# Making two VectorE blocks in one instruction, in a ring of three double slots

**Profiler page.** One profiled execution on the slowest core, in us unless ns is written; L12 is line 12 of the kernel. 1 busy time (PEld: TensorE's weight loads), 2 busy tenths in 40 slices (PEclk: granted clock), 3 DMA queues, 4 the chain that ended last, 5 costly groups with the idle time before them and its releaser, 6 DMA issues.

```text
span 1257.6 us, 14606 instructions
## 1 busy us (share of the span) xinstructions
PE 1130.5 (90%) x5376; PEld 418.3 (33%) x5376; DVE 1131.7 (90%) x572; ACT 696.6 (55%) x1221; POOL 951.8 (76%) x619
## 2 busy tenths in 40 slices
PE   0078799999999999999999999998999899998997
PEld 0023233333333333333333333333333333333234
DVE  0089799998999999999999999998999999998793
ACT  0046464755557464665566475565647565575561
POOL 7767988888887987888878788788878888736400
PEclk9999899999999999999999999999999999999998
DMA  3445426163543617254463606355281635436000
GB/s 90 144 184 187 139 85 225 29 214 104 168 160 114 211 29 236 67 186 139 130 195 86 226 18 213 112 168 158 72 248 28 211 98 185 141 118 201 1 1 1
DMA packets 64902, 167.36 MB, mean 133 GB/s; under 512 B 14304, under 2 KB 23280, under 8 KB 64832
## 3 DMA queue, kind: packets, MB, share of 16 engines
q1 hardware_dynamic: 48416, 162.20, 35.8%
q0 software_dynamic: 16384, 4.23, 6.0%
q10 hardware_dynamic: 32, 0.01, 0.0%
HBM read 157.98 MB, written 8.40 MB: 132 GB/s over the span
## 4 chain that ended last, share of the span: by engine, by line
PE 33%; DVE 29%; issue 13%; POOL 10%; ACT 6%; DMA 2%; SPq 1%; ACTq 0%; DVEq 0%; POOLq 0%
DVE z L587 27%; PE acc L383 24%; PE acc L355 5%; POOL zp L271 4%; POOL zp L283 3%; POOL looked_up L255 3%; ACT xk L479 3%; PE stage L404 2%; ACT xk_pool L487 1%; DVE zvec L597 1%; DMA x_scratch<-x_t 1%; PE acc L361 1%; ACT zs L495 1%; ACT zcross L506 0%; DMA rep<-x_scratch 0%
## 5 line engine op out<-in xcount | busy, mean ns | idle before, releaser
L587 DVE TENSOR_TENSOR z<-x_b,xk 128x2048 f32<-128x2048 f32 x471 | 1040.8, 2275 | 39.7 <-PE acc L383 39.6
L383 PE MATMUL acc<-z,w_cin 128*64 128x512 f32 x3768 | 905.3, 596 | 42.6 <-POOL zp L283 33.1
L255 POOL DMA_INDIRECT looked_up<-tbl,idx x512 | 491.5, 960 | 148.9 <-issue 142.7
L383 PEld LDWEIGHTS acc<-z,w_cin 128*64 128x64 f32 x3768 | 293.6, 137 | 621.8 <-issue 574.9
L473 ACT ACTIVATE xk<-acc 64x512 f32<-64x512 f32 x256 | 145.9, 570 | 356.0 <-DVE z L587 184.7
L479 ACT ACTIVATE xk<-acc 32x512 f32<-32x512 f32 x512 | 288.8, 564 | 95.5 <-DVE z L587 88.7
L271 POOL TENSOR_TENSOR zp<-x_b,rep 128x2048 f32<-128x2048 f32 x60 | 272.7, 4569 | 64.8 <-issue 47.4
L283 POOL TENSOR_TENSOR zp<-x_b,xk_pool 128x2048 f32<-128x2048 f32 x41 | 187.3, 4569 | 61.4 <-issue 29.4
L383 PE MATMUL acc<-zp,w_cin 128*64 128x512 f32 x328 | 157.4, 625 | 0.0
L495 ACT ACTIVATE zs<-acc 128x512 f32<-128x512 f32 x96 | 104.4, 1125 | 40.2 <-PE acc L383 31.8
L355 PE MATMUL acc<-zp,w_s 128*64 128x512 f32 x480 | 109.5, 598 | 0.0
(11 more groups left out here) (23 smaller groups left out, 197.2 us busy)
## 6 DMA issues: line engine op xcount, KB each, us to landing
x_b<-x_scratch SPq DMA_DIRECT2D x256, 512.0 KB, 6.5
rep<-x_scratch SPq DMA_DIRECT2D x32, 512.0 KB, 4.7
looked_up<-tbl,idx POOLq DMA_INDIRECT x512
x_scratch<-x_t SPq DMA_DIRECT2D x32, 256.0 KB, 2.3
w_cin<-w SPq DMA_DIRECT2D x2, 512.0 KB, 4.8
wt_s<-wt SPq DMA_DIRECT2D x1, 512.0 KB, 6.2
wt_s<-wt SPq DMA_DIRECT2D x1, 256.0 KB, 5.7
mlp_in<-dense_t SPq DMA_DIRECT2D x16, 8.0 KB, 9.2
```

The lines of the kernel that those rows point to most:

```text
L255: pool.indirect_dma_start(out=looked_up[:, g % 2, m * D:(m + 1) * D], out_offset=None, in_=tables[m], in_offset=bass.IndirectOffsetOnAxis( ...
L383: last = nc.tensor.matmul(to[H * c:H * (c + 1)], w_cin[:, layer - 1, k], block_at((s, j, c))[:, u], start=(k == 0), stop=(k == KT - 1))
L587: nc.vector.tensor_tensor(block_at((s, j, c)), x0_b[:, at, :, c], xk[:, 2 * arr + c].unsqueeze(1).to_broadcast([P, T, N]), ALU.mult,).then ...
```

**Old kernel.**

| What | Before |
|---|---|
| Median of three runs | 1260.39 us (1254.25 to 1261.22) |
| The profiled execution: time, span | 1259.34 us, 1257.6 us |
| Mean granted TensorE clock | 0.985 |
| TensorE busy | 1130.5 us, 90% of the span |
| VectorE busy | 1131.7 us, 90% |
| ScalarE busy | 696.6 us, 55% |
| GpSimd busy | 951.8 us, 76% |
| VectorE's blocks (L587): number, busy, mean of one | 471, 1040.8 us, 2275 ns |
| GpSimd's last blocks (L283): number, mean of one | 41, 4569 ns |

**Computes.**

```python
e = jnp.stack([tbl_0[ids[:, 0]], ..., tbl_31[ids[:, 31]]], axis=1)   # (2048, 32, 16)
xk, outs = e, []
for W in (W0, W1, W2):                                               # (32, 32 or 64, 64)
    xk = relu(einsum('bmd,bhd,mhk->bkd', e, xk, W))
    outs.append(sum(xk, axis=2))
h = concatenate([concatenate(outs, axis=1), dense_ctx], axis=1)      # (2048, 208)
h = maximum(h @ W_top1 + b_top1, 0)
h = maximum(h @ W_top2 + b_top2, 0)
y = h @ W_top3
```

**Change tried.** One VectorE instruction makes the blocks of both chunks, 128 x 4096; where GpSimd makes the second chunk's block, the instruction covers the first chunk alone. The ring z has three slots of two blocks each, one slot for each j whether one or two blocks are made; GpSimd's ring zp has four slots. Semaphores count j's instead of blocks.

```diff
-ZR = 7
-PR = 3
+ZR = 3
+PR = 4
...
-        z = sb("z", [P, ZR, T, N])
+        z = sb("z", [P, ZR, T, 2, N])
...
         for s in range(STEPS):
             for j in range(4):
-                for c in range(2):
-                    if not (s in POOL_STEPS and (j, c) == (3, 1)):
-                        dve_made[s, j, c] = len(dve_made) + 1
+                dve_made[s, j] = len(dve_made) + 1
...
-        dve_used = [used[b[:-1]] for b in dve_made]
+        dve_used = [used[b] for b in dve_made]
...
                 if s > 0:
                     last = (s - 1, 2 + arr, c)
-                    act.wait_ge(z_ready, dve_made[last if last in dve_made else (s - 1, arr, c)])
+                    act.wait_ge(z_ready, dve_made[s - 1, arr if last in pool_made else 2 + arr])
...
-            def room(b):
-                n = dve_made[b] - 1
+            def products(s, j):
+                i, arr = j // 2, j % 2
+                at, loads = half_of(s // 4, s % 2, i)
+                if s % 4 < 2 and arr == 0:
+                    dve.wait_ge(x0b_loaded[at], T * DMA * loads)
+                if i == 0:
+                    dve.wait_ge(xk_ready, 4 * s + 2 * arr + 2)
+                n = dve_made[s, j] - 1
                 if n >= ZR:
                     dve.wait_ge(blocks_used, dve_used[n - ZR])
-
-            def products(s, j, c):
-                if (s, j, c) not in dve_made:
-                    return
-                i, arr = j // 2, j % 2
-                at, loads = half_of(s // 4, s % 2, i)
-                if s % 4 < 2 and arr == 0 and c == 0:
-                    dve.wait_ge(x0b_loaded[at], T * DMA * loads)
-                if i == 0:
-                    dve.wait_ge(xk_ready, 4 * s + 2 * arr + c + 1)
-                room((s, j, c))
+                made = 1 if (s, j, 1) in pool_made else 2
                 nc.vector.tensor_tensor(
-                    block_at((s, j, c)), x0_b[:, at, :, c],
-                    xk[:, 2 * arr + c].unsqueeze(1).to_broadcast([P, T, N]), ALU.mult,
+                    z[:, n % ZR, :, 0:made], x0_b[:, at, :, 0:made],
+                    xk[:, 2 * arr:2 * arr + made].unsqueeze(1).to_broadcast([P, T, made, N]), ALU.mult,
                 ).then_inc(z_ready, 1)
...
                 for j in range(4):
-                    for c in range(2):
-                        products(4 * g + 2, j, c)
+                    products(4 * g + 2, j)
```

More of the change, by code:

```diff
@@ L62, in build @@
         rep = sb("rep", [P, PAIRS, 2, N])
-        z = sb("z", [P, ZR, T, N])
+        z = sb("z", [P, ZR, T, 2, N])
         zp = sb("zp", [P, PR, T, N])
         w0_s = sb("w0_s", [P, T, H])
-        w0_t = z[:, 0, 0, 0:T * H].rearrange("p (t k) -> p t k", t=T)
+        w0_t = z[:, 0, 0, 0, 0:T * H].rearrange("p (t k) -> p t k", t=T)
         w_sq = sb("w_sq", [P, CHUNKS, H])
@@ L127, in build @@
         for p in range(PAIRS):
-            for c in range(2):
-                dve_made[0, p, "l0", c] = len(dve_made) + 1
+            dve_made[0, p, "l0"] = len(dve_made) + 1
         for s in range(STEPS):
             for j in range(4):
-                for c in range(2):
-                    if not (s in POOL_STEPS and (j, c) == (3, 1)):
-                        dve_made[s, j, c] = len(dve_made) + 1
+                dve_made[s, j] = len(dve_made) + 1
         for g in range(G):
@@ L152, in build @@
                 used[g + 1, 1, "l0"] = len(used) + 1
-        dve_used = [used[b[:-1]] for b in dve_made]
+        dve_used = [used[b] for b in dve_made]
         pool_used = [used[b[:-1]] for b in pool_made]
         def block_at(b):
-            if b in dve_made:
-                return z[:, (dve_made[b] - 1) % ZR]
+            if b not in pool_made:
+                return z[:, (dve_made[b[:-1]] - 1) % ZR, :, b[-1]]
             return zp[:, (pool_made[b] - 1) % PR]
@@ L181, in load_rep @@
                 if g == 1:
-                    sp.wait_ge(z_ready, dve_made[0, p, "l0", 1])
+                    sp.wait_ge(z_ready, dve_made[0, p, "l0"])
                 elif g > 1:
@@ L195, in load_half @@
                     s, j = 4 * (n // 4) + 2 + n % 4 // 2, 2 * (n % 2) + 1
[L196 to L199, removed]
+                    sp.wait_ge(z_ready, dve_made[s, j])
+                    if (s, j, 1) in pool_made:
                         sp.wait_ge(zp_ready, pool_made[s, j, 1])
@@ L335, in blocks_ready @@
                 for b in blocks:
-                    if b in dve_made:
-                        pe.wait_ge(z_ready, dve_made[b])
+                    if b in pool_made:
+                        pe.wait_ge(zp_ready, pool_made[b])
                     else:
-                        pe.wait_ge(zp_ready, pool_made[b])
+                        pe.wait_ge(z_ready, dve_made[b[:-1]])
             def layer0(g, p):
@@ L612, in iteration @@
                 for j in range(4):
-                    for c in range(2):
-                        products(4 * g + 1, j, c)
+                    products(4 * g + 1, j)
                     if j == 2 and g > 0:
@@ L618, in iteration @@
                 for j in range(4):
-                    for c in range(2):
-                        products(4 * g + 2, j, c)
+                    products(4 * g + 2, j)
                 for j in range(4):
-                    for c in range(2):
-                        products(4 * g + 3, j, c)
+                    products(4 * g + 3, j)
                     if j == 1:
@@ L627, in iteration @@
                     for j in range(4):
-                        for c in range(2):
-                            products(4 * g + 4, j, c)
+                        products(4 * g + 4, j)
             dve.wait_ge(weights_loaded, WEIGHTS)
@@ L637, in _ @@
                 dve.wait_ge(x0b_loaded[at], T * DMA * loads)
[L638 to L642, removed]
+                nc.vector.tensor_tensor(
+                    z[:, p], x0_b[:, at], rep[:, p].unsqueeze(1).to_broadcast([P, T, 2, N]), ALU.mult,
+                ).then_inc(z_ready, 1)
             for j in range(4):
-                for c in range(2):
-                    products(0, j, c)
+                products(0, j)
             for g in range(G):
```

**Forecast.** The prediction took VectorE to bound the kernel where the change acts: 1260 - 13 (fixed cost) + 14 (waits for ScalarE's tiles) + 6 (ring) = 1267 us, range 1242 to 1288.

**Effect.** The edit cost 8.6% of the run time.

The changed kernel took 1368.95 us (median of 4 runs, 1361.91 to 1375.54) beside 1260.81 us for the kernel before: a ratio of 1.086 (95% interval 1.082 to 1.090), 108 us slower. The profiled execution has a span of 1373.7 us, 116 us longer, at a mean granted clock of 0.949 (before: 0.985).

What follows compares the result with a forecast made beforehand.

Steps and rivals of the forecast that it cites:

- the side (slower): Whole kernel: slower by over 0.5%, chance 0.45; within 0.5% had 0.28, faster by over 0.5% had 0.27.
- The two waits that the prediction named: On VectorE: +14 us waiting for ScalarE's tiles at step boundaries, and +6 us waiting for room in the ring.
- VectorE bounds the kernel: Where the change acts, VectorE's blocks run back to back, 2.198 us each from start to start, so VectorE sets the time.
- The fixed cost: On VectorE: about 0.0625 us per instruction, saved on each of 215 merged pairs, 13 us less.
- TensorE loses nothing: On TensorE: merging costs it nothing, since it waited for both chunks already.
- The first wait, ScalarE's tiles: At 32 step boundaries without a reduce: VectorE waits some 0.45 us each for ScalarE to refill tiles, +14 us.
- The ring: VectorE's ring holds three pairs, not three and a half; the third pair waits for TensorE's step before: +6 us, at most 20.
- GpSimd's fourth block: In GpSimd's ring, the added fourth block was counted as nothing.

Runs made afterwards that it cites:

- four double slots: The changed kernel with four double slots instead of three, GpSimd's ring at three, look-up descriptor memory halved, output row moved into another tile: 1300.44 us, ratio 1.033.

**Why the prediction was wrong.**

The range of 1242 to 1288 us did not hold the 1369 us; the side (slower) was right and the size was not. The two waits that the prediction named, for ScalarE's tiles and for a free slot, are the two that act; it looked for their price on VectorE, and most of it is paid by TensorE.

**The main cause.** The merged instruction for a step's last pair and the shallower ring lie one behind the other on a single path that TensorE waits for. TensorE uses a step's first pair, which frees a slot; VectorE makes the step's last pair; ScalarE refills the crossed tiles (the state's tiles that the second and fourth pair read) and, behind them in its order, writes the small MLP's hidden outputs h1 and h2; TensorE needs those before layer 0 (the first layer of the next iteration's rows) and the next step. With only that last pair made in two instructions again, and the three-slot ring kept, the kernel took 1291 us instead of 1369. With only the late release put into the kernel before (the crossed tiles refilled after the pair instead of after each block), it took 1295 us; with only one of its seven slots taken away (and a fourth block for GpSimd's ring, which changed nothing in the changed kernel), 1292. So the late release costs 36 us alone, the ring 32 to 34 alone, and both together 108.

**Why more than the sum.** For h2, in the last of an iteration's four steps (4g+3), the time from slot to tiles is one block of 2.2 us with either part alone, because the other block is made already or need not be waited for; with both it is a merged one of 4.4 us. TensorE's wait for h2 was 9.4 us in all with the late release alone, 9.9 with the ring of six single slots, and 37.0 with both: a pause of 0.7 us became one of 2.8, with the lower clock behind it (layer 0 took 5.35 us instead of 3.65). TensorE waits so 14 times.

**VectorE bounds the kernel: half true.** Its blocks ran back to back, but TensorE was as busy (90% of the span each), and the engines were tied by waits. The fixed cost fell as worked out, 0.063 us on each of 215 pairs, 13.5 us. It bought nothing: with 192 pairs merged, seven blocks' room in the ring and the early release kept, the kernel took 1259.9 us, a ratio of 1.000, and VectorE waited for TensorE 55.7 us instead of 39.6. The Trainium skill, in "Vector Engine (DVE) Microarchitecture Reference", section 5.2, gives about 75 ns of fixed cost per instruction after queue overlap, measured on integer streams. The trace here shows 63 ns for these f32 products.

**TensorE loses nothing: the step that failed.** I argued that TensorE waited for both chunks already and so could not lose by merging. That holds for the blocks (its matmuls waited 7.5 us for VectorE's blocks before and 5.7 after). It leaves out what TensorE gets from ScalarE: its waits for h1 and h2 rose from 11.3 to 63.6 us, and the three groups of matmuls that run between these waits and the next step grew by 36.9 us. With the MLP's outputs put ahead of the tiles in ScalarE's order, 53 of the 108 us came back, although a wait of 30.8 us for ScalarE's read-out of the accumulator then took the place of a part.

**The first wait, ScalarE's tiles: right on VectorE, wrong on the path.** 14 us were forecast at VectorE and 13.3 measured there. But the late release cost 36 us, which show at TensorE: 2.76 instead of 1.00 us of waiting for h1 in step 4g+2 of an odd iteration, with slower matmuls behind it.

**The ring: the term that was mis-sized most.** 6 us, 20 at most, were allowed. I looked at the third pair's wait for the step before and took it as a delay that a buffer absorbs. The binding wait was another: a step has four pairs, so three slots make its last pair wait for the same step's first. The estimate was read from a step 4g+1, where the changed kernel's last pair does not wait; in a step 4g+3 and the step 4g behind it that pair waited 5.30 and 5.41 us. Seven single slots are exactly the blocks of a step whose last block GpSimd makes (41 of 64 steps), and hold all of them while TensorE has not begun. The ring of six alone cost 34 us; in the change VectorE's wait for TensorE went from 39.6 to 165.3 us.

**GpSimd's fourth block: right.** Its ring of four blocks instead of three was counted as nothing; the changed kernel with three again took 1370 us.

**What stays open.** With the MLP's outputs early the kernel is still 4.4% slower than before, with 113 us of VectorE waiting for TensorE. The read-out of the accumulator, still behind the tiles, is one wait that keeps the path closed there; no run moved it as well, so its price is not shown. How the 34 us of the ring alone divide was not tested either.

**What to carry to other kernels.**

A merged instruction saves a fixed cost on its own engine and delays every release to the end of the longer instruction: before merging, list all who wait for the first half (here ScalarE, for the slots it refills), and follow what stands behind them in their order. Count a ring in the units of the loop it decouples: a ring that holds one whole step lets an engine run through the next step's start; one slot less ties it to the consumer inside the same step. When two changes lengthen the same path, test each alone and both together, as their costs don't add.

**What the runs showed of the hardware.**

After 14 us of unbroken work at 1.00, a pause of TensorE of 2.99 us was followed by a granted clock of 0.50 in the next 4 us (the lower level, 1.2 GHz); behind one of 2.79 us it was 0.74 over 6.6 us. Pauses of 0.66 and 1.00 us left it at full speed (layer 0 took 3.65 us behind both). The length alone does not settle it: a pause of 2.43 us, with the MLP's outputs written early, was followed by 0.60 in the next 2.6 us, and one of 2.58 us, with four double slots, by 1.00. The slow matmuls cost 2.9 us behind the pause of 2.99 (3.78 instead of 2.05 us for the 16 matmuls that read h1, 4.81 instead of 3.65 in layer 0) and 1.7 us in layer 0 behind the one of 2.79.

Halving the memory for the look-ups' descriptors cost 18 us: a single look-up kept its 0.96 us, but GpSimd's idle time ahead of the 512 look-ups went from 143 to 174 us, its longest gap from 0.3 to 2.6 us. In the same run VectorE's small additions took 17 us longer in all.

Three of these additions (64 x 128) took 0.88 us in all in one iteration of the changed kernel and 3.01 in one of the kernel before, where GpSimd's multiplication (608.99 to 613.55 us) overlapped them (611.32 to 614.33). Their mean over the run was 680 ns in the kernel before, 283 in the changed kernel and 1033 with the halved memory, where one iteration's three took 4.41 us from 621.49, again beside a multiplication (620.57 to 625.12). The overlap fits these times; no run isolated it.
